# Flamingo attention layer with a routed FFN: a new order in the preparation

## The diff under test

The slabs come in another order, and the PSUM banks 0 to 3 are dealt over weight slabs and two blocks of token rows (`BANKS`). The token rows are normalised in two halves of 512, on VectorE instead of GpSimd, and copied from PSUM to `xT`. Before the first projection only batch 0 (256 tokens) is scaled and rounded; the other six pieces (three batches, two halves of the width each) are done inside items 2, 4, 9, 10, 11 and 12. The two halves of the context have PSUM banks of their own, one power serves both, and the affine writes back to `kxn`; the head and tail splits of the context keys move behind the values and the first projection. The last value slab (15) and the first split of the output weights move into item 0, the normalisation for item 1 too. The transposes of item 0's heads come before the last two weight products instead of behind the second projection, and the context values are copied in 8 transfers instead of 16, behind slab 14.

```diff
-SLABS = ((K_CK, 0), (K_CK, 1), (K_CV, 1), (K_CV, 0), (K_Q, 0), (K_V, 0), (K_K, 0), (K_QX, 0),
-         (K_Q, 1), (K_QX, 1), (K_Q, 2), (K_QX, 2), (K_K, 1), (K_Q, 3), (K_QX, 3), (K_V, 1))
+SLABS = ((K_CK, 0), (K_CK, 1), (K_Q, 0), (K_K, 0), (K_QX, 0), (K_CV, 1), (K_CV, 0), (K_V, 0),
+         (K_Q, 1), (K_QX, 1), (K_K, 1), (K_Q, 2), (K_QX, 2), (K_Q, 3), (K_QX, 3), (K_V, 1))
+TOKENS = NW, NW + 1
+BANKS = (0, 1, 2, TOKENS[0], 3, 4, 8, 9, 10, 11, TOKENS[1], 12, 13, 14)
+QUANT_ITEMS = {2: (1, 0), 4: (1, 1), 9: (2, 0), 10: (2, 1), 11: (3, 0), 12: (3, 1)}
...
+for n in range(2, 5):
+    slab(n)
 tokens(1)
...
-for b in range(B):
-    rows = slice(SC * (b % 2), SC * (b % 2) + SC)
+for r in range(2):
     for h in range(2):
-        to = slice(SC * h, SC * h + SC)
-        sp.dma_start(vxhi[to, b * G * D:(b + 1) * G * D], vshi[rows, b // 2, :]).then_inc(s["ld_vx"], 16)
-        sp.dma_start(vxlo[to, b * G * D:(b + 1) * G * D], vslo[rows, b // 2, :]).then_inc(s["ld_vx"], 16)
-for n in range(12, NW + NP):
+        to, rows = slice(SC * h, SC * h + SC), slice(SC * r, SC * r + SC)
+        for o, i in ((vxhi, vshi), (vxlo, vslo)):
+            sp.dma_start(o[to, :].rearrange("p (m r n) -> p m r n", m=2, r=2)[:, :, r, :], i[rows, :, :]).then_inc(s["ld_vx"], 16)
+for n in range(15, NW + NP):
...
-def ln_transposes(c):
-    pe.wait_ge(s["x1_done"], NT)
-    pe.wait_ge(s["vx_lo" if c else "kx_aff"], 2)
-    for n in range(NT):
-        last = nc.tensor.transpose(bank(4 + 2 * c + n // 4, P, (n % 4) * P), x1[:, n * H + c * P:n * H + (c + 1) * P], ident)
-    last.then_inc(s["lnT_ps"], 1)
+def bank_free(v):
+    if v >= 0:
+        n, c = BANKS[v // 2], v % 2
+        if n < NW:
+            pe.wait_ge(s["wlo_done"], unit(n, c) + 1)
+        else:
+            pe.wait_ge(s["ln_out"], 2 * (n - NW) + c + 1)
+def ln_transposes(h):
+    pe.wait_ge(s["x1_done"], 4 * h + 4)
+    for c in range(C):
+        v = turn(TOKENS[h], c)
+        bank_free(v - 4)
+        for n in range(4):
+            last = nc.tensor.transpose(bank(v % 4, P, n * P), x1[h][:, n, c * P:(c + 1) * P], ident)
+        last.then_inc(s["lnT_ps"], 1)
...
 pe.wait_ge(s["ld_cst"], 16)
 weight_product(0)
 weight_product(1)
+weight_product(2)
+pe.wait_ge(s["ctx_hi"], 1)
+pe.wait_ge(s["ctx_lo"], 1)
+pe.wait_ge(s["wlo_done"], 4)
 context_keys(0)
+ln_transposes(0)
+context_keys(1)
+weight_product(3)
 weight_product(4)
+context_transposes(0)
+context_transposes(1)
+pe.wait_ge(s["v_hi"], 4)
+pe.wait_ge(s["v_lo"], 4)
 context_values(0)
-context_transposes(0)
-weight_product(6)
-context_keys(1)
+weight_product(8)
 context_values(1)
-weight_product(7)
-context_transposes(1)
-ln_transposes(1)
-ln_transposes(0)
-weight_product(8)
 weight_product(9)
...
-pe.wait_ge(s["y1_done"], 8)
-for kind, n in ((0, 4), (1, 7), (2, 6)):
-    pe.wait_ge(s["quant"], 5 + kind)
+pe.wait_ge(s["quant"], 2)
+pe.wait_ge(s["vx_lo"], 2)
+for kind, n in ((0, 2), (2, 3), (1, 4)):
     pe.wait_ge(s["wlo_done"], unit(n, 1) + 1)
     project(0, (kind,), 4, fresh=True)
-pe.wait_ge(s["quant"], 8)
 pe.wait_ge(s["v_lo"], 6)
 project(0, (3,), 4, fresh=True)
 weight_product(10)
 weight_product(11)
+ln_transposes(1)
 weight_product(12)
+pe.wait_ge(s["xn_done"], 1)
+pe.wait_ge(s["vraw_done"], 1)
+transpose_heads(0, 0, 2, 4)
+transpose_heads(0, 2, 2, 4, 5)
+transpose_heads(0, 8, 1, 1, 4)
 weight_product(13)
 weight_product(14)
 pe.wait_ge(s["wlo_done"], 2 * len(turned))
+pe.wait_ge(s["ln_out"], 4)
 project(1, (0, 2, 1, 3), fresh=True)
-pe.wait_ge(s["xn_done"], 1)
-transpose_heads(0, 0, 2, 4)
-transpose_heads(0, 2, 2, 4, 3)
-transpose_heads(0, 8, 1, 1, 4)
-pe.wait_ge(s["ld_vx"], 16 * 4 * B)
-pe.wait_ge(s["vraw_done"], 1)
+pe.wait_ge(s["ld_vx"], 16 * 8)
 pe.wait_ge(s["aff_done"], 3)
...
-def scaled(n):
-    k, c = n % 4, 1 - n // 4
-    act.wait_ge(s["kx_var"], 2)
+def ln_out(h):
+    for c in range(C):
+        act.wait_ge(s["lnT_ps"], 2 * h + c + 1)
+        copy(xT[:, c, h * 512:(h + 1) * 512], bank(turn(TOKENS[h], c) % 4)).then_inc(s["ln_out"], 1)
+def inputs_out(b, c):
     act.wait_ge(s["inputs_ready"], 1)
-    act.wait_ge(s["lnT_ps"], 2 - c)
-    if n >= 4:
-        act.wait_ge(s["quant"], n - 3)
-    copy(y1[n % 4], ps[:, 4 + 2 * c:6 + 2 * c, :].rearrange("p a b -> p (a b)"), scale=in_w[:, 2 * k + c:2 * k + c + 1],
-         bias=in_b[:, 2 * k + c:2 * k + c + 1]).then_inc(s["y1_done"], 1)
+    act.wait_ge(s["ln_out"], 2 * (b // 2) + c + 1)
+    wait(act, "quant", 2 * b + c - 1)
+    for k in range(4):
+        last = copy(yb[:, c, k, :], xT[:, c, b * S:(b + 1) * S], scale=in_w[:, 2 * k + c:2 * k + c + 1], bias=in_b[:, 2 * k + c:2 * k + c + 1])
+    last.then_inc(s["y1_done"], 1)
 w_evacuate(0)
 w_evacuate(1)
 act.wait_ge(s["ld_ctx"], 16)
 copy(chi, cT).then_inc(s["ctx_hi"], 1)
-straight_heads(2)
-straight_heads(3)
+w_evacuate(2)
+straight_heads(5)
 context_squares(0)
+ln_out(0)
+context_squares(1)
+inputs_out(0, 0)
+inputs_out(0, 1)
+straight_heads(6)
+w_evacuate(3)
+context_affine(0)
+context_affine(1)
 w_evacuate(4)
-straight_heads(5)
 context_value_heads(0)
-context_affine(0)
+straight_heads(7)
+context_value_heads(1)
 key_split_heads(0)
-w_evacuate(6)
-context_squares(1)
-context_value_heads(1)
-w_evacuate(7)
-scaled(0)
-context_affine(1)
-scaled(1)
-scaled(2)
-scaled(3)
+w_evacuate(8)
 key_split_heads(1)
-scaled(4)
-scaled(5)
-scaled(6)
-scaled(7)
-w_evacuate(8)
 w_evacuate(9)
...
+    if i == 0:
+        act.wait_ge(s["ld_vx"], 16 * 8)
+        proj_split(0)
...
+    if i == 0:
+        straight_heads(15)
...
+    if i in QUANT_ITEMS:
+        inputs_out(*QUANT_ITEMS[i])
...
 copy_v(0, 0, 4)
 w_evacuate(10)
 w_evacuate(11)
+ln_out(1)
 w_evacuate(12)
+affine(0, (0, 1, 2), (7, 5, 4))
 w_evacuate(13)
 w_evacuate(14)
 act.wait_ge(s["red_done"], 1)
 squares(1)
 copy_v(1, 1)
-act.wait_ge(s["ld_vx"], 16 * 4 * B)
-affine(0, (0, 1, 2), (7, 3, 4))
-proj_split(0)
-straight_heads(15)
...
-def token_stats():
-    for n in range(NT):
-        if n % 4 == 0:
-            dve.wait_ge(ld_x[n // 4], 16)
+def token_stats(h):
+    tiles = range(4 * h, 4 * h + 4)
+    dve.wait_ge(ld_x[h], 16)
+    for n in tiles:
         V.bn_stats(bn[:, n, :], x_sb[:, n * H:(n + 1) * H]).then_inc(s["bn_done"], 1)
-    for n in range(NT):
-        dve.wait_ge(s["bn_done"], n + 1)
+    for n in tiles:
+        dve.wait_ge(s["bn_done"], 4 * h + n + 1)
         last = V.bn_aggr(mv[:, n, :], bn[:, n, :])
-    last.then_inc(s["bn_done"], 1)
-    dve.wait_ge(s["bn_done"], NT + 1)
-    V.tensor_scalar(ve[:, :], mv[:, :, 1], 1.0 + EPS, EPS * EPS, ALU.mult, ALU.add).then_inc(s["ve_done"], 1)
+    last.then_inc(s["bn_done"], 4)
+    dve.wait_ge(s["bn_done"], 8 * h + 8)
+    V.tensor_scalar(ve[:, 4 * h:4 * h + 4], mv[:, 4 * h:4 * h + 4, 1], 1.0 + EPS, EPS * EPS, ALU.mult, ALU.add).then_inc(s["ve_done"], 1)
+def token_rows(h):
+    dve.wait_ge(s["rs_done"], h + 1)
+    for n in range(4):
+        t = 4 * h + n
+        V.tensor_scalar(x1[h][:, n, :], x_sb[:, t * H:(t + 1) * H], mv[:, t, 0:1], rs8[:, t:t + 1], ALU.subtract, ALU.mult).then_inc(s["x1_done"], 1)
...
-def quantise(q):
-    parts = [(q + u, (q + u) % 4, 1 - (q + u) // 4) for u in range(2)]
-    for n, k, c in parts:
-        dve.wait_ge(s["y1_done"], n + 1)
-        V.tensor_scalar(h1[n % 4], y1[n % 4], NUDGE, TOP, ALU.mult, ALU.min).then_inc(s["clip_done"], 1)
-    for n, k, c in parts:
-        dve.wait_ge(s["clip_done"], n + 1)
-        V.tensor_scalar(h1[n % 4].bitcast(U16), h1[n % 4].bitcast(U16), MAGIC, MAGIC, ALU.add, ALU.subtract).then_inc(s["rounded"], 1)
-    for n, k, c in parts:
-        dve.wait_ge(s["rounded"], n + 1)
-        V.tensor_scalar(xq[:, k, c, :], h1[n % 4], -TOP, None, ALU.max).then_inc(s["quant"], 1)
+def clip(b, c):
+    dve.wait_ge(s["y1_done"], 2 * b + c + 1)
+    V.tensor_scalar(hb16[:, c, :, :], yb[:, c, :, :], NUDGE, TOP, ALU.mult, ALU.min).then_inc(s["clip_done"], 1)
+def nearest(b, c):
+    dve.wait_ge(s["clip_done"], 2 * b + c + 1)
+    V.tensor_scalar(hb16[:, c, :, :].bitcast(U16), hb16[:, c, :, :].bitcast(U16), MAGIC, MAGIC, ALU.add, ALU.subtract).then_inc(s["rounded"], 1)
+def lower(b, c):
+    dve.wait_ge(s["rounded"], 2 * b + c + 1)
+    V.tensor_scalar(xq[:, :, c, b * S:(b + 1) * S], hb16[:, c, :, :], -TOP, None, ALU.max).then_inc(s["quant"], 1)
...
 w_tail(0)
+token_stats(0)
 w_tail(1)
 dve.wait_ge(s["ctx_hi"], 1)
 V.tensor_tensor(clo, cT, chi, ALU.subtract).then_inc(s["ctx_lo"], 1)
+token_rows(0)
+w_tail(2)
 context_sums(0)
-token_stats()
+token_stats(1)
+context_sums(1)
+context_eps()
+clip(0, 0)
+clip(0, 1)
+nearest(0, 0)
+nearest(0, 1)
+lower(0, 0)
+lower(0, 1)
+context_normalise(0)
+context_normalise(1)
+w_tail(3)
 w_tail(4)
-context_normalise(0)
 context_value_tails(0)
-w_tail(6)
-key_split_tails(0)
-context_sums(1)
 context_value_tails(1)
-context_normalise(1)
-w_tail(7)
-dve.wait_ge(s["kxT_ps"], 2)
-quantise(0)
-quantise(2)
-key_split_tails(1)
-quantise(4)
-quantise(6)
 w_tail(8)
 w_tail(9)
...
+    if first:
+        normalise(1, 1)
...
```

(153 more changed lines are left out.)

6 lines of the change are left out of this document (removed).

## The computation

```python
def _div_clamp_fp8(x, scale):
    y = jnp.clip(x / scale, -448, 448).astype(bfloat16).astype(float32)
    return y.astype(float8_e4m3fn).astype(float32)
def _fp8_linear_pertensor(x, wq, w_scale, in_scale):
    xq = _div_clamp_fp8(x, in_scale)
    return jnp.einsum('bsi,oi->bso', xq * in_scale, wq) * w_scale
...
ln_out = _ln(hidden_states, ln_w, ln_b)          # hidden_states is _layernorm(x)
q  = _ln(_fp8_linear_pertensor(ln_out, wq, wq_scale, q_in_scale).reshape(b, s, g, hpg, d), qln_w, qln_b)
k  = _ln(_fp8_linear_pertensor(ln_out, wk, ...).reshape(b, s, g, d), kln_w, kln_b)
v  = _fp8_linear_pertensor(ln_out, wv, ...)
qx = _ln(_fp8_linear_pertensor(ln_out, wqx, ...), qxln_w, qxln_b)
core = _gqa(q, k, v)                             # softmax(q k' / sqrt(d)) v
kx, vx = jnp.split(jnp.einsum('bsi,oi->bso', cond, w_kv_x), 2, axis=-1)
kx = _ln(kx.reshape(b, sc, g, d), kxln_w, kxln_b)
xout = _gqa(qx, kx, vx)
catq = _div_clamp_fp8(jnp.concatenate([core, xout], axis=-1), proj_smooth)
x = x + tanh(g_xattn) * (catq @ wproj.T) * (proj_in_scale * proj_w_scale)
...
x = x + tanh(g_ffn) * ffn(_layernorm(x))         # 8 experts, top 2, and a shared FFN
```

## The kernel as it stood

| | before |
|---|---|
| time, median of 3 (lowest to highest) | 548.48 us (543.45 to 548.61) |
| the profiled execution's own time | 548.76 us |
| its span in the profile | 547.0 us |
| mean granted TensorE clock | 0.963 of full speed |
| PE busy | 489.9 us, 90% |
| DVE busy | 432.4 us, 79% |
| ACT busy | 384.9 us, 70% |
| POOL busy | 322.1 us, 59% |
| chain that ended last, by engine | PE 79%, DVE 9%, ACT 5%, POOL 3% |

### Its profile

The page is one execution under the profiler, slowest core; times in us unless marked ns, Lnnn a source line. Parts: engine busy times, 40 slices in busy tenths (PEclk is TensorE's granted clock), DMA queues, the critical chain, the costliest instruction groups (busy, mean ns, idle before and its releaser), DMA issues.

```text
span 547.0 us, 12469 instructions
## 1 busy us (share of the span) xinstructions
PE 489.9 (90%) x4285; PEld 392.0 (72%) x4285; DVE 432.4 (79%) x967; ACT 384.9 (70%) x1066; POOL 322.1 (59%) x367
## 2 busy tenths in 40 slices
PE   5683975899999999999999999999999885789986
PEld 4362863788888888888888888888887752566755
DVE  3551956799999888888888999989999978586634
ACT  3552945898889777877788788878888764476641
POOL 0725016688777756676667667765777510787740
PEclk9786896999999999999999999999999999799999
DMA  8727351211121000000000000000111321454225
GB/s 265 215 60 194 84 187 33 78 46 41 40 66 53 1 2 1 2 2 1 3 2 1 1 3 1 2 1 2 40 40 37 120 78 40 106 170 96 87 79 181
DMA packets 16576, 33.61 MB, mean 61 GB/s; under 512 B 2973, under 2 KB 9633, under 8 KB 16514
## 3 DMA queue, kind: packets, MB, share of 16 engines
q1 hardware_dynamic: 14306, 27.69, 16.9%
q0 software_dynamic: 2208, 5.12, 3.3%
HBM read 25.46 MB, written 6.16 MB: 58 GB/s over the span
## 4 chain that ended last, share of the span: by engine, by line
PE 79%; DVE 9%; ACT 5%; POOL 3%; issue 2%; DMA 1%; DVEq 0%; SPq 0%; ACTq 0%; POOLq 0%
PE ps L381 62%; PE ps L480 6%; PE ps L531 5%; PE ps L537 2%; POOL xn L1711 2%; PE ps L734 2%; POOL rstd L1716 1%; DVE wlo L1140 1%; PE ps L715 1%; ACT q L779 1%; DVE xn L1214 1%; DMA ring<-in_wall 1%; DVE late L1449 1%; DVE var L1205 1%; DVE bn L1097 0%
## 5 line engine op out<-in xcount | busy, mean ns | idle before, releaser
L1731 POOL TENSOR_SCALAR late<-late,rinv 128x256 f32<-128x256 f32 x128 | 72.1, 575 | 73.9 <-DVE rinv L1246 73.9
L381 PE MATMUL ps<-whi,xq 128*128 128x128 f16 (+1 forms) x512 | 93.3, 249 | 5.9 <-DVE xn L1217 3.1
L381 PE MATMUL ps<-wlo,xq 128*128 128x128 bf16 (+1 forms) x512 | 89.8, 249 | 0.0
L1722 POOL TENSOR_TENSOR qklo<-q,late 128x512 bf16<-128x512 f32 x64 | 74.1, 1158 | 25.0 <-DVE late L1226 25.0
L904 ACT ACTIVATE late<-ps,negmax 128x256 f32<-128x256 f32 x128 | 59.5, 470 | 30.9 <-DVE negmax L1238 30.9
L1716 POOL TENSOR_TENSOR rstd<-var,mhalf 128x10 f32<-128x10 f32 x32 | 63.0, 1970 | 22.0 <-DVE var L1209 22.0
L779 ACT ACTIVATE q<-ps,aff 128x512 f32<-128x512 f32 (+2 forms) x98 | 71.2, 729 | 6.6 <-PE ps L436 5.2
L381 PE MATMUL ps<-late,vuse 128*128 128x256 f32 x256 | 67.8, 392 | 0.8 <-ACT late L779 0.8
L381 PE MATMUL ps<-phi,catq 128*128 128x256 f16 x256 | 57.7, 273 | 1.2 <-DVE catq L1280 1.2
L381 PEld LDWEIGHTS ps<-whi,xq 128*128 128x128 f16 x512 | 50.7, 99 | 10.4 <-issue 3.5
L381 PE MATMUL ps<-plo,catq 128*128 128x256 bf16 x256 | 57.6, 273 | 0.0
(11 more groups left out here) (211 smaller groups left out, 1339.3 us busy)
## 6 DMA issues: line engine op xcount, KB each, us to landing
ring<-in_wall SPq DMA_DIRECT2D x16, 512.0 KB, 3.8
ring<-in_ffn SPq DMA_DIRECT2D x11, 512.0 KB, 3.6
ring<-in_wp SPq DMA_DIRECT2D x8, 512.0 KB, 4.3
ring<-sums SPq DMA_DIRECT2D x8, 256.0 KB, 4.7
rows<-stage SPq DMA_DIRECT2D x2, 768.0 KB
x_sb<-in_x SPq DMA_DIRECT2D x2, 512.0 KB, 8.2
vxhi<-phi SPq DMA_DIRECT2D x8, 128.0 KB, 2.4
vxlo<-plo SPq DMA_DIRECT2D x8, 128.0 KB, 2.5
```

The costliest lines, as they stand in the source:

```text
L381: return nc.tensor.matmul(o, lhsT, rhs, start=start, stop=stop, **k)
L1722: PL.tensor_tensor(qklo[:, cols], q32[:, cols], qk[:, cols], ALU.subtract).then_inc(s["qlo_done"], 1)
L1731: last = PL.tensor_scalar(prob[:, cols], prob[:, cols], rinv[:, n:n + 1], 1.0, ALU.mult, ALU.mult)
```

## Measured

New time over old: 1.0557, so slower.

The kernel after the change took 575.82 us (median of 4 runs, 573.86 to 579.28), the kernel before 545.97 us over the runs made beside it. The ratio is 1.0557 with a 95% interval of 1.0466 to 1.0647: 5.6% slower. The profiled execution took 576.29 us, its span is 574.3 us, against 547.0.

The account below looks back on a forecast made before the run. The prediction took the preparation to precede the first item and TensorE to bound the 32 items behind it. Gain 18 us, minus 4 for item 0 and 3 for six pieces: 11 us less, 548.5 to 537.5 us, range 529 to 546.

Parts of the forecast that it names:

- The first projection: In the preparation: with only 256 tokens rounded first and four VectorE rows, it starts at about 46 us, 16 earlier.
- The first scores: End of the preparation: at about 72 us, some 18 earlier, as slabs no longer queue behind the context value copies.
- Item 0: First attention item: taking the last value slab and first output weight split costs about 4 us on ScalarE.
- The six pieces: Quarter-batch pieces in six items: about 1.5 us on ScalarE and 1.3 on VectorE each, charged 3 us in all.
- The other side: Strongest counter-case: added item work lands on TensorE, 6 x 2.8 us plus item 0's 4; preparation gains only 16; 553 us.

## Looking back

### Why the prediction was wrong

The kernel was forecast at 537.5 us (529 to 546), 2% faster; it took 575.8, 5.6% slower. The main cause is the place of the scaling and rounding pieces in items 2, 4, 9, 10, 11 and 12. Items 2 to 13 took 27.0 us more than before. With the same passes moved in the same kernel, the scaling behind the probability copies and the rounding one item later, that fell to 2.7 us and the kernel took 549.9 us.

The forecast was the sum -18 + 4 + 3 (preparation, item 0, six pieces). The two traces have -8.9 + 6.8 + 27.0 us in their place, and 2.5 us elsewhere: 1.0 in item 1, 0.5 in items 14 to 30, 1.0 behind them.

- **The first projection, forecast at 46 us.** This held: it started at 43.9, against 61.9 before. Four row passes on VectorE took 1.38 us where GpSimd's eight had taken 9.64, and only 256 tokens were scaled and rounded ahead of it.
- **The first scores, forecast 18 us earlier.** Half of it came at most: the first maximum was at 81.9 us against 90.8 in the profiled execution of the kernel before, and with the same preparation it was at 85.9 in another execution, so the gain is 4 to 9 us. I had looked at the slabs and the context copies, not at the three small tables: the loop ahead of them in SyncE's program goes to slab 14 now, where it went to slab 11 (the diff above leaves this line out). ScalarE waits for them ahead of the first squares and stood idle for 6.25 us, until 53.2. With the tables ahead of slab 12 the first maximum came at 76.0 us. What holds it back from the forecast 72 stays open.
- **Item 0, charged 4 us.** It took 6.8 us more (20.1 against 13.3). The larger part is the last value slab: its split on ScalarE and GpSimd stands ahead of what item 1 needs. With that slab back ahead of item 0, the item took 15.7 us, and item 1 took 10.8 instead of 11.8. The rest goes with the normalisation for item 1, which was made ahead of item 0 before: TensorE waited 5.4 us for it, until 3.9 us behind the first maximum, where before the wait of 3.1 us ended 0.2 us behind it. No run moved it by itself. To the start of item 1 I had forecast a gain of 14 us; the change gave 2.1, and with the tables, the slab and the pieces moved it was 12.1.
- **The six pieces, charged 3 us in all.** This is the step that failed. It compared the added work, 1.5 us on ScalarE and 1.3 on VectorE for each piece, with the free time of the two engines in an item (VectorE 11.6% later, ScalarE 4.8 and VectorE 3.1 of 40 us in the early items). The amount was indeed worth 2.7 us, but the place of the work in the two programs, which the step left out, cost 24.3 us more. Each of these engines runs its program in the written order. The four scaling passes (2.06 us) stand ahead of a copy that TensorE's value products need almost at once: in the kernel before, the copy ended about 0.1 us ahead of the products that read it. TensorE's idle time ahead of all 256 value products was 0.8 us together before and 21.0 after. The clip stands ahead of the accumulation that frees the bank of those products, and waits for the same passes. TensorE stood idle 3.02 to 3.04 us in each of the six items, 18.1 us together.
- **How the 27.0 us divide.** With the rounding moved away and the scaling left in place, items 2 to 13 took 16.3 us more than before; in the kernel before, with nothing but four ScalarE passes added at that place in the six items, 16.5 us. Taken away in this order, the place of the rounding, with the clip ahead of the accumulation, costs 10.7 us, that of the scaling 13.6, and the amount 2.7. The first two hang together, since the clip is late because it waits for the scaling; no run moved the scaling and left the rounding, so the split between them holds for this order alone.
- **The clock.** I had no term for it. The 27.0 us are read from the trace as 18.1 us of idle time in the six gaps, 6.1 us of slow work behind three of them (the same 42 products took 7.85, 6.82 and 6.82 us instead of 5.14; the granted clock there was first 0.50, which is 1.2 of 2.4 GHz, and then 1.00), and three times 0.63 us of later idle time behind the other three; that makes 26.1. No run held the clock by itself. The Trainium skill, "TensorE: Matmul & The Clock Gate", Part 1 (The HAM clock gate), says that the throttled state is the default and that activity releases it. This trace agrees behind the first gap, with 0.50 of full speed until 130.6 us and 1.00 after it; behind the second the clock was at 1.00 throughout.
- **The other side.** "Every added microsecond in the items lands on TensorE" gave 553 us, and even that was 23 us too low. It summed 2.8 us of work for each piece, where each of the six items lost 3.9 to 5.2 us, because it summed work and not the time that TensorE has to wait for it, left out the clock, and took the preparation's gain as safe.

### What to carry to other kernels

An idle share says how much work an engine can take, not where. Put new work behind the last instruction that the bottleneck engine waits for with no slack, on every engine that takes part, and look for a second instruction that waits for the new one. A stall of TensorE costs more than its length when the clock falls in it; here that was 6.1 us beside 18.1. When transfers are put in another order, follow the small ones at the end of the queue and what waits for them.

### What the runs showed of the hardware

Equal gaps did not have equal prices. Of six gaps of 3.02 to 3.04 us in the changed kernel, three were followed by TensorE at 0.50 of its clock, for about 3 to 5.6 us, and three by none of it. In the kernel before with the added ScalarE passes, a gap of 1.93 us in item 9 was followed by three microseconds at 0.50, while with only the rounding moved the gap of 1.93 us in item 2 left the clock at 1.00.

VectorE's subtraction for `qklo` (128x256) took 1.28 us in item 2 of the changed kernel, where it started at 125.45 us beside GpSimd's own subtraction (125.29 to 126.45), and so it did in all six items with a piece. It took 0.43 us in item 3, at 139.39 us, where GpSimd was still in its power for `rstd` (138.19 to 140.16, 128x10) and its subtraction came at 140.12. In the kernel before it took 0.43 us in every item from 105 to 270 us. The Trainium skill, "GPSIMD Engine Reference", section 1 (Specifications), says that GpSimd's SBUF interfaces are shared with VectorE, with contention for VectorE instructions that have two SBUF inputs, as this subtraction has. The 1.28 us beside GpSimd's subtraction agree with it; beside the power no such delay is seen. In item 2 TensorE did not wait for it, since its slow value products ran until 128.7 us; in item 4 the same 1.28 us stand in the chain of waits ahead of item 4's 0.63 us of later idle time.
